# VectorE's copy of an output accumulator placed ahead of a chunk's product in a gated feed-forward

## The chip, the cores and the metric

The kernel runs on one core of a Trainium2 chip. The metric is device time in microseconds (us), the median of several runs of the same program. Lower is better. The profile is of one further execution, whose own time is given beside its span.

## The reference, cut to what matters

The program is two transformer layers on 4096 tokens of width 256: cross attention, a routed feed-forward with 16 experts, a second cross attention, and a dense gated feed-forward. The change lies in the last of these alone:

```python
x = x + _L1_ffn_ref(_layernorm(x, axis=-1), w_gate, w_up, w_down)

def _L1_ffn_ref(x, w_gate, w_up, w_down):      # weights: integers times 1/127
    gate = jnp.einsum('bsd,hd->bsh', x, wg)    # hidden width 768
    up = jnp.einsum('bsd,hd->bsh', x, wu)
    h = jax.nn.silu(gate) * up
    return jnp.einsum('bsh,dh->bsd', h, wd)
```

## The kernel before

The function is `gated_ffn`. The 4096 tokens are worked in eight units of 512 tokens (`U`), and the hidden width in six chunks of 128 (`HC`). Values are kept as a sum of two 16-bit halves, a high and a low one, and multiplied as such.

Each engine runs its own program of steps, `step(u, b, n, g, d)`, with u from -1 to 8. A step overlaps three units: `n` normalises and transposes unit u+1, `g` makes the gate and up projections of unit u and their product, `d` makes the down projection of unit u-1 and stores it. Steps 1 to 6 do all three. Step 7 has no `n`, step 8 has only `d`. Steps 1 to 6 are three turns of a loop over two steps.

The engines pass work by semaphores, and each engine takes its instructions strictly in the order written. In a full step these orders are:

- TensorE: G0, G1, Y0, G2, Y1, G3, Y2, G4, Y3, T, G5. G*j* (L2122) are the eight matmuls of chunk j into `ps_g[:, j % 2]`. Y*t* (L2131) are the twelve matmuls of the down projection of 128 tokens into `ps_y[:, t % 2]`. T (L2140) are the 16 transposes of the next unit into `ps_x`.
- VectorE: product 0, statistics, product 1, xn, product 2, copy 0, product 3, copy 1, product 4, copy 2, xlo, product 5, copy 3. Product *j* (L2070) writes `hf[:, j % 2]` from the up accumulator and the activation `sg`. xn (L2083, four instructions) is the normalised input. Copy *t* (L2095) scales Y*t*'s accumulator, adds the residual `xres` and writes `yout`. xlo (L2066) evicts the low half of the transposes.
- ScalarE: silu *j* (L2023) writes `sg` from the gate accumulator. High *j* (L2029) is the 16-bit rounding of product j. At j = 2 the high half of xn (`xs[:, 0]`, L2035) comes ahead of silu 2. At j = 5 xhi (L2038) comes ahead of silu 5.
- GpSimd: low *j* (L1996) is product j less its high half. After low 0 come the two instructions that make `rstd` (L2005, L2007). After low 1 comes the low half of xn (`xs[:, 1]`, L2011), which T needs.
- SyncE issues the loads of `xin` and `xres` and the store of `yout`.

Two accumulators of the down projection are in use in turn, so Y*t* waits for copy *t*-2:

```python
pe.wait_ge(out_done, c1 + 4 * (u - 1) + j - 2)          # ahead of Y(j-1)
pe.wait_ge(hf_done, c1 + 6 * u + j - 1)                 # ahead of Gj: product j-2
dve.wait_ge(hlo_done, c1 + 6 * u + j - 1)               # ahead of product j: low j-2
```

G0 of the next unit waits for xhi and xlo, and Y0 for low 5 of the step before.

Of the kernel before, what the change touches and what calls it, by code (L numbers as in the profile page):

```python
# [7 lines left out]
ALU = mybir.AluOpType  # L8
# [10 lines left out]
D = 256  # L19
# [1870 lines left out]
def gated_ffn(nc, tile_bank, fw, x_in, x_out):  # L1890
# [7 lines left out]
    S = float(np.float32(1.0 / 127.0))  # L1898
    WSCALE = FEED_SCALE
    HSCALE = 2.0 ** -4  # L1900
    with ExitStack() as ctx:
        def sb(name, shape, dt=F32):
            return ctx.enter_context(nc.sbuf_tensor(f"ff_{name}", shape, dt))

        def sem(name):
            return tile_bank.again()
# [3 lines left out]
        ps_y = ctx.enter_context(nc.psum_tensor("ff_ps_y", [P, 2, U], F32))  # L1910
# [4 lines left out]
        xres = sb("xres", [P, 2, QT, D])  # L1915
# [5 lines left out]
        yout = sb("yout", [P, 2, QT, D])  # L1921
# [4 lines left out]
        c1 = CREDIT  # L1926
        res_loaded = [sem("res_loaded0"), sem("res_loaded1")]
# [4 lines left out]
        stored = [sem("stored0"), sem("stored1")]  # L1932
# [7 lines left out]
        def start(eng, sems):  # L1940
            for s in sems:
                eng.sem_inc(s, CREDIT)

        def run_units(eng, step):

            step(-1, 1, True, False, False)
            step(0, 0, True, True, False)
            with eng.Fori(0, UN // 2 - 1) as r:
                step(r * 2 + 1, 1, True, True, True)
                step(r * 2 + 2, 0, True, True, True)  # L1950
            step(UN - 1, 1, False, True, True)
            step(UN, 0, False, False, True)

        with nc.Block(no_gpsimd_drain=True) as block:
            @block.sync
            def _(sp):
                def step(u, b, more, here, d):
                    if more:

                        sp.wait_ge(xn_done, c1 + 4 * (u + 1))  # L1960
                        sp.dma_start(xin[:, b], x_in(u + 2)).then_inc(x_loaded[b], 16)
                    if here:

                        sp.wait_ge(out_done, c1 + 4 * (u - 1))
                        sp.dma_start(xres[:, b], x_in(u)).then_inc(res_loaded[b], 16)
                    if d:
                        sp.wait_ge(out_done, c1 + 4 * u)
                        sp.dma_start(x_out(u - 1), yout[:, 1 - b]).then_inc(stored[1 - b], 16)

                for b in range(2):  # L1970
                    sp.dma_start(xin[:, b], x_in(b)).then_inc(x_loaded[b], 16)
                    sp.sem_inc(stored[b], 16)
                step(0, 0, True, True, False)
                with sp.Fori(0, UN // 2 - 2) as r:
                    step(r * 2 + 1, 1, True, True, True)
                    step(r * 2 + 2, 0, True, True, True)
                step(UN - 3, 1, True, True, True)
                step(UN - 2, 0, False, True, True)
                step(UN - 1, 1, False, True, True)
                step(UN, 0, False, False, True)  # L1980
                for b in range(2):
                    sp.wait_ge(stored[b], 16 + 16 * (UN // 2))
# [65 lines left out]
            @block.vector  # L2048
            def _(dve):
                start(dve, counters["dve"])  # L2050
                nc.vector.memset(ones[:], 1.0).then_inc(flagged, 1)
                dve.wait_ge(fw.summed, FEED_PARTS)
                nc.vector.reduce_max(largest[:], fw.lows[:], AX_X).then_inc(flagged, 1)
                dve.wait_ge(flagged, 2)
                nc.vector.tensor_scalar(largest[:], largest[:], 0.0, None, ALU.is_gt).then_inc(flagged, 1)
                dve.wait_ge(counted, 1)
                nc.vector.tensor_scalar(count[:], ps_y[0:1, 0, 0:1], 1.0, None, ALU.min).then_inc(flagged, 1)
                dve.wait_ge(flagged, 4)
                nc.vector.tensor_copy(any_low[:], count[:]).then_inc(flagged, 1)

                def step(u, b, n, g, d):
                    m = u + 1
                    for j in range(HC):
                        if n and j == 5:
                            dve.wait_ge(xt_done, c1 + m + 1)
                            nc.vector.tensor_copy(xlo[:, 1 - b], ps_x[:, 1]).then_inc(xlo_done, 1)  # L2066
                        if g:
                            dve.wait_ge(sg_done, c1 + 6 * u + j + 1)
                            dve.wait_ge(hlo_done, c1 + 6 * u + j - 1)
                            nc.vector.scalar_tensor_tensor(hf[:, j % 2], ps_g[:, j % 2, 1], S * HSCALE / WSCALE, sg[:, j % 2], ALU.mult, ALU.mult).then_inc(hf_done, 1)  # L2070
                        if n and j == 0:
                            dve.wait_ge(x_loaded[1 - b], (m - (1 - b)) * 8 + 16)
                            for q in range(QT):
                                nc.vector.bn_stats(stats[:, q], xin[:, 1 - b, q]).then_inc(stats_done, 1)  # L2074
                            for q in range(QT):
                                dve.wait_ge(stats_done, c1 + 4 * m + 1 + q)
                                dve.sem_inc(apart, 1)
                                nc.vector.bn_aggr(mv[:, q], stats[:, q]).then_inc(mv_done, 1)
                        if n and j == 1:
                            dve.wait_ge(rstd_done, c1 + m + 1)  # L2080
                            dve.wait_ge(xsl_done, c1 + m)
                            for q in range(QT):
                                nc.vector.tensor_scalar(xn[:, q], xin[:, 1 - b, q], mv[:, q, 0:1], rstd[:, q:q + 1],  # L2083
                                                        ALU.subtract, ALU.mult).then_inc(xn_done, 1)
                        if d and j >= 2:
                            t = j - 2
                            dve.wait_ge(y_done, c1 + 4 * (u - 1) + t + 1)
                            if t == 0:
                                dve.wait_ge(res_loaded[1 - b], (u - 1 - (1 - b)) * 8 + 16)
                                if isinstance(u, int):  # L2090
                                    if (u - 1) // 2 > 0:
                                        dve.wait_ge(stored[1 - b], 16 + 16 * ((u - 1) // 2))
                                else:
                                    dve.wait_ge(stored[1 - b], 16 + (u - 1 - (1 - b)) * 8)
                            nc.vector.scalar_tensor_tensor(yout[:, 1 - b, t], ps_y[:, t % 2, 0:D], S / (HSCALE * WSCALE), xres[:, 1 - b, t],  # L2095
                                                           ALU.mult, ALU.add).then_inc(out_done, 1)
                run_units(dve, step)

            @block.tensor
# [197 lines left out]
```

## Time and profile before

| | us |
|---|---|
| median of 3 runs | 1435.01 (1433.81 to 1439.51) |
| the profiled execution's own time | 1433.08 |
| its span, first to last instruction | 1431.3 |
| the feed-forward's full steps 1 to 6, transposes to transposes | 18.47 and 18.62 each, in turn |
| busy over the span: TensorE, VectorE, ScalarE, GpSimd | 1130.1, 984.6, 728.9, 809.1 |

The profile gives for each instruction its start and its duration on its engine, and for the idle time ahead of it the engine and line that released it. Matmuls are pipelined, so the duration of one is longer than the distance to the next. "PEclk" is the granted clock of TensorE as a share of 2.4 GHz.

### The profile page before, as it was taken

To read this page: it belongs to the slowest core of one execution; us is meant where nothing else is said; L and a number is where in the kernel's file an instruction comes from. 1 tells how busy PE (TensorE), PEld (TensorE's weight loads), DVE (VectorE), ACT (ScalarE), POOL (GpSimd) and SP (SyncE) were. 2 spreads that over 40 slices of the span, in tenths; PEclk is the share of its full clock that TensorE was granted. 3 is DMA by queue.
4 is the path that set the end of the run, shared out by engine and by line. 5 is a ranking of instruction groups with operands and counts; after the bars stand their busy time and mean duration, and the time that the engine had idled before them with its cause. 6 is when DMAs were issued, how large, how long until landed. Compare 5 with 4: busy or idle time off the path is not lost. (4 is left out here: it accounts for less than half of the span.)

```text
span 1431.3 us, 34843 instructions
## 1 busy us (share of the span) xinstructions
PE 1130.1 (79%) x10915; PEld 854.2 (60%) x10916; DVE 984.6 (69%) x2344; ACT 728.9 (51%) x1395; POOL 809.1 (57%) x917
## 2 busy tenths in 40 slices
PE   5877989999970288899999993455888888649997
PEld 3455666666640177779999993334666666425554
DVE  7755878888741299788888885566888887234452
ACT  3577667676750145445555552214656666424442
POOL 4445365756566456667777764457777760035553
PEclk8898999999995599999999997657999999869999
DMA  7443452332110346543334363543675541121221
GB/s 209 106 118 96 111 92 73 87 83 58 43 46 9 87 154 165 91 128 121 121 119 123 118 166 101 126 122 92 176 195 149 140 118 55 31 89 46 88 73 60
DMA packets 139526, 149.66 MB, mean 105 GB/s; under 512 B 39888, under 2 KB 114640, under 8 KB 139352
## 3 DMA queue, kind: packets, MB, share of 16 engines
q1 hardware_dynamic: 112672, 97.51, 23.9%
q0 software_dynamic: 17920, 37.84, 11.2%
q10 hardware_dynamic: 8800, 12.59, 3.2%
q8 instruction: 76, 1.25, 0.4%
q14 instruction: 58, 0.48, 0.2%
HBM read 83.90 MB, written 38.40 MB: 85 GB/s over the span
## 5 line engine op out<-in xcount | busy, mean ns | idle before, releaser
L582 ACT ACTIVATE l_pt<-l_ps_t 128x512 f32<-128x512 f32 (+1 forms) x512 | 244.9, 494 | 207.7 <-PE l_ps_t L1300 203.5
L925 DVE TENSOR_REDUCE l_mx<-l_ps_s 128x2 f32<-128x512 f32 (+1 forms) x512 | 276.3, 551 | 97.3 <-PE l_ps_s L1178 93.9
L1781 PE MATMUL cp_ps_g<-cp_xt,ro_wexp 128*128 128x256 f16 x1920 | 229.7, 278 | 11.2 <-ACT cp_xt L1711 9.2
L1781 PEld LDWEIGHTS cp_ps_g<-cp_xt,ro_wexp 128*128 x1920 | 186.9, 100 | 37.7 <-issue 13.4
L1617 POOL DMA_INDIRECT cp_rows<-moe_rows,cp_now x160 | 163.8, 1024 | 74.5 <-DVE cp_now L1670 35.3
L464 POOL DMA_INDIRECT l_picked<-expert_rows,ah_slots x128 | 132.9, 1038 | 46.9 <-issue 38.7
L535 POOL DMA_INDIRECT row_tokens<-l_token_id,ro_pos x128 | 125.9, 984 | 42.5 <-issue 42.3
L1622 POOL TENSOR_TENSOR cp_a_lo<-cp_act_f,cp_a_hi 128x512 f16<-128x512 f32 x80 | 93.4, 1168 | 64.1 <-ACT cp_a_hi L1750 61.4
L1742 ACT ACTIVATE cp_sg<-cp_gate 128x512 f32<-128x512 f32 x80 | 50.4, 630 | 145.3 <-DVE cp_gate L1676 145.3
L1178 PE MATMUL l_ps_s<-ro_wexp 96*128 96x256 f16 x512 | 104.3, 289 | 20.9 <-DVE l_mx L925 8.5
L1792 PE MATMUL cp_ps_y<-ro_wexp,cp_a_hi 128*128 x640 | 110.2, 274 | 4.0 <-POOL cp_a_lo L1622 2.4
L1300 PE MATMUL l_ps_t<-ro_wexp 100*128 100x256 f16 x512 | 101.0, 280 | 13.6 <-ACT l_pt L582 12.9
L1996 POOL TENSOR_TENSOR ff_hlo<-ff_hf,ff_hhi 128x512 f16<-128x512 f32 x48 | 55.2, 1158 | 74.0 <-ACT ff_hhi L2029 74.0
L1676 DVE TENSOR_SCALAR cp_gate<-cp_ps_g,ex_g_bias 128x256 f32<-128x256 f32 x160 | 69.9, 478 | 32.5 <-PE cp_ps_g L1781 30.9
L1178 PE MATMUL l_ps_s<-l_ks,l_qs 104*128 104x128 f16 x512 | 71.7, 230 | 24.6 <-DVE l_mx L925 15.9
L1711 ACT COPY cp_xt<-cp_ps_x 128x1024 f16<-128x1024 f16 x80 | 80.4, 1005 | 20.7 <-PE cp_ps_x L1766 15.8
L1792 PE MATMUL cp_ps_y<-ro_wexp,cp_a_lo 128*128 x320 | 87.7, 274 | 0.0
L2070 DVE SCALAR_TENSOR_TENSOR ff_hf<-ff_ps_g,ff_sg 128x512 f32<-128x512 f32 x48 | 33.2, 692 | 65.3 <-ACT ff_sg L2023 56.9
L1300 PE MATMUL l_ps_t<-l_qs,l_ks 108*128 108x128 f16 x512 | 70.5, 224 | 7.3 <-ACT l_pt L582 7.0
L1178 PEld LDWEIGHTS l_ps_s<-ro_wexp 96*128 96x128 f16 x512 | 46.1, 103 | 44.2 <-DVE l_mx L925 21.5
L1792 PEld LDWEIGHTS cp_ps_y<-ro_wexp,cp_a_hi 128*128 128x128 f16 x640 | 62.7, 98 | 16.1 <-issue 7.4
L1750 ACT CAST cp_a_hi<-cp_act_f 128x512 f16<-128x512 f32 x80 | 49.4, 618 | 39.6 <-DVE cp_act_f L1685 39.6
(271 smaller groups left out, 2795.6 us busy)
## 6 DMA issues: line engine op xcount, KB each, us to landing
expert_rows<-cp_yout SPq DMA_DIRECT2D x80, 256.0 KB
x<-l_yout SPq DMA_DIRECT2D x64, 128.0 KB
ro_wexp<-l_nat SPq DMA_DIRECT2D x96, 64.0 KB
ro_wexp<-l_nat SPq DMA_DIRECT2D x48, 128.0 KB
l_ks<-l_nat SPq DMA_DIRECT2D x96, 64.0 KB
l_qs<-l_nat SPq DMA_DIRECT2D x48, 128.0 KB
ro_raw<-in_gate_up ACTq DMA_DIRECT2D x10, 512.0 KB, 6.3
l_cin<-in_ctxT SPq DMA_DIRECT2D x16, 256.0 KB, 4.6
```

Source lines behind the costliest of these rows:

```text
L464: nc.gpsimd.indirect_dma_start(picked[:, n % 2, q, k], None, y_rows, bass.IndirectOffsetOnAxis(ap=slots[:, n * QT + q, k:k + 1], axis=0)). ...
L535: nc.gpsimd.indirect_dma_start(route.table, bass.IndirectOffsetOnAxis(ap=route.pos[:, t, k:k + 1], axis=0), token_id[:, t:t + 1], None).th ...
L582: nc.scalar.activation(pt[:, h % 8], ps_t[:, at % 2, :, 0:span], ACT.Exp).then_inc(exp_done, 1)
L925: nc.vector.reduce_max(mx[:, n % 2, :, 8 * (k % 2) + k // 2], ps_s[:, at % 2, :, 0:span], AX_X).then_inc(max_done, 1)
L1178: last = nc.tensor.matmul(ps_s[:, at % 2, q, 0:span], qs[0:rows_s, n % KQ, h // 2, q * P:q * P + P], ks[0:rows_s, n % KQ, 8 * (h % 2) + h ...
L1300: last = nc.tensor.matmul(ps_t[:, at % 2, kt, 0:span], ks[0:rows_t, u % KQ, key_head, kt * P:kt * P + P], qs[0:rows_t, u % KQ, h // 2, see ...
L1617: nc.gpsimd.indirect_dma_start(rows[:, n, h], None, route.rows_dram[:, :], bass.IndirectOffsetOnAxis(ap=now[:, n, h:h + 1], axis=0)).then_ ...
L1622: nc.gpsimd.tensor_tensor(a_lo[:, b], act_f[:, b], a_hi[:, b], ALU.subtract).then_inc(alo_done, 1)
L1676: nc.vector.tensor_scalar(gate[:, b, m], ps_g[:, b, m], g_bias[:, bass.ds(e, 1), m], LIMIT * WS, ALU.add, ALU.min).then_inc(gate_done, 1)
L1711: nc.scalar.copy(xt[:, b], ps_x[:, b]).then_inc(xt_copied, 1)
L1781: last = nc.tensor.matmul(ps_g[:, b, m], route.wexp[:, bass.ds(e, 1), cols:cols + P].rearrange("p o n -> p (o n)"), xt[:, b, part, c], sta ...
L1792: last = nc.tensor.matmul(ps_y[:, b, h], a[:, b, c, h * P:h * P + P], route.wexp[:, bass.ds(e, 1), cols:cols + D].rearrange("p o n -> p (o ...
```

## The change

In VectorE's step, the copy of an output accumulator into `yout`, with its waits, moves from behind the product (and the normalisation) of the same j to ahead of the product. VectorE's order in a full step becomes: product 0, statistics, product 1, xn, copy 0, product 2, copy 1, product 3, copy 2, product 4, xlo, copy 3, product 5. No instruction is added or removed, and no other engine's program is touched.

```diff
                         if n and j == 5:
                             dve.wait_ge(xt_done, c1 + m + 1)
                             nc.vector.tensor_copy(xlo[:, 1 - b], ps_x[:, 1]).then_inc(xlo_done, 1)
+                        if d and j >= 2:
+                            t = j - 2
+                            dve.wait_ge(y_done, c1 + 4 * (u - 1) + t + 1)
+                            if t == 0:
+                                dve.wait_ge(res_loaded[1 - b], (u - 1 - (1 - b)) * 8 + 16)
+                                if isinstance(u, int):
+                                    if (u - 1) // 2 > 0:
+                                        dve.wait_ge(stored[1 - b], 16 + 16 * ((u - 1) // 2))
+                                else:
+                                    dve.wait_ge(stored[1 - b], 16 + (u - 1 - (1 - b)) * 8)
+                            nc.vector.scalar_tensor_tensor(yout[:, 1 - b, t], ps_y[:, t % 2, 0:D], S / (HSCALE * WSCALE), xres[:, 1 - b, t],
+                                                           ALU.mult, ALU.add).then_inc(out_done, 1)
                         if g:
                             dve.wait_ge(sg_done, c1 + 6 * u + j + 1)
                             dve.wait_ge(hlo_done, c1 + 6 * u + j - 1)
...
-                        if d and j >= 2:
-                            t = j - 2
...
```

## Rows read from the trace of the kernel before

**Rows 1.** Stretches of the feed-forward: length, busy time by engine, granted clock, DMA

```profile
1341.95:1360.42 18.47, 16.83 (x114) 10.12 (x112) 9.19 (x24) 8.49 (x14) 10.19 (x9) 1.00 0.27 85
...
1397.51:1410.00 12.49, 12.39 (x83) 7.14 (x81) 4.73 (x9) 5.44 (x10) 5.75 (x5) 1.00 0.29 85
...
1419.60:1431.30 11.70, 7.08 (x48) 5.40 (x48) 1.70 (x4) 0.00 (x0) 0.05 (x1) 0.81 0.21 70
```

**Rows 2.** Waits from 1300 to 1432: us in total, times, longest

```profile
PE ff_ps_y L2131 <- DVE ff_yout L2095: 9.2, 6, 1.6
```

**Rows 3.** TensorE in steps 3 and 4: start, duration, idle before and releaser

```profile
1341.95 1.06 PE L2140 MATMUL ff_ps_x<-ff_ident,ff_xs 128*128 128x128 f16 x16
...
1348.37 0.28 PE L2131 MATMUL ff_ps_y<-fw_wd,ff_hhi 128*128 128x256 f16 x1 [0.18 <-POOL ff_hlo L1996]
...
1354.23 0.38 PE L2122 MATMUL ff_ps_g<-ff_xlo,fw_wu 128*128 128x512 f16 x1
1356.07 0.28 PE L2131 MATMUL ff_ps_y<-fw_wd,ff_hhi 128*128 128x256 f16 x1 [1.46 <-DVE ff_yout L2095]
...
1357.39 0.38 PE L2122 MATMUL ff_ps_g<-ff_xhi,fw_wg 128*128 128x512 f16 x1
...
1359.12 0.27 PE L2131 MATMUL ff_ps_y<-fw_wd,ff_hhi 128*128 128x256 f16 x1
1360.43 1.06 PE L2140 MATMUL ff_ps_x<-ff_ident,ff_xs 128*128 128x128 f16 x16
...
1363.05 0.38 PE L2122 MATMUL ff_ps_g<-ff_xhi,fw_wg 128*128 128x512 f16 x1
```

**Rows 4.** VectorE in step 4, from xn to product 5

```profile
1352.00 1.39 DVE L2083 TENSOR_SCALAR ff_xn<-ff_xin,ff_mv,ff_rstd 128x256 f32<-128x256 f32 x4 [1.60 <-POOL ff_rstd L2007]
1354.99 0.69 DVE L2070 SCALAR_TENSOR_TENSOR ff_hf<-ff_ps_g,ff_sg 128x512 f32<-128x512 f32 x1 [1.61 <-ACT ff_sg L2023]
1355.60 0.41 DVE L2095 SCALAR_TENSOR_TENSOR ff_yout<-ff_ps_y,ff_xres 128x256 f32<-128x256 f32 x1
1356.80 0.69 DVE L2070 SCALAR_TENSOR_TENSOR ff_hf<-ff_ps_g,ff_sg 128x512 f32<-128x512 f32 x1 [0.79 <-POOL ff_hlo L1996]
...
1360.01 0.69 DVE L2070 SCALAR_TENSOR_TENSOR ff_hf<-ff_ps_g,ff_sg 128x512 f32<-128x512 f32 x1 [2.18 <-ACT ff_sg L2023]
...
1361.52 0.69 DVE L2066 COPY ff_xlo<-ff_ps_x 128x1024 f16<-128x1024 f16 x1 [0.49 <-PE ff_ps_x L2140]
1363.88 0.69 DVE L2070 SCALAR_TENSOR_TENSOR ff_hf<-ff_ps_g,ff_sg 128x512 f32<-128x512 f32 x1 [1.66 <-ACT ff_sg L2023]
```

**Rows 5.** ScalarE in step 4

```profile
1353.42 1.04 ACT L2035 CAST ff_xs<-ff_xn 128x1024 f16<-128x1024 f32 x1 [4.01 <-DVE ff_xn L2083]
1354.37 0.59 ACT L2023 ACTIVATE ff_sg<-ff_ps_g 128x512 f32<-128x512 f32 x1
```

**Rows 6.** GpSimd in steps 3 and 4

```profile
1338.18 2.13 POOL L2011 TENSOR_TENSOR ff_xs<-ff_xn,ff_xs 128x1024 f16<-128x1024 f32 x1
...
1345.95 2.28 POOL L1996 TENSOR_TENSOR ff_hlo<-ff_hf,ff_hhi 128x512 f16<-128x512 f32 x2 [2.77 <-ACT ff_hhi L2029]
...
1355.54 1.16 POOL L1996 TENSOR_TENSOR ff_hlo<-ff_hf,ff_hhi 128x512 f16<-128x512 f32 x1 [3.58 <-ACT ff_hhi L2029]
1356.66 2.13 POOL L2011 TENSOR_TENSOR ff_xs<-ff_xn,ff_xs 128x1024 f16<-128x1024 f32 x1
1358.75 1.16 POOL L1996 TENSOR_TENSOR ff_hlo<-ff_hf,ff_hhi 128x512 f16<-128x512 f32 x1
```

**Rows 7.** The page's DMA issues: count, size, median us from issue to landing

```profile
ff_xres<-x SPq DMA_DIRECT2D x8, 512.0 KB, 5.1
```

**Rows 8.** TensorE in steps 7 and 8: Y2 of step 7, Y0 of step 8

```profile
1409.93 0.27 PE L2131 MATMUL ff_ps_y<-fw_wd,ff_hhi 128*128 128x256 f16 x1
...
1419.95 0.42 PE L2131 MATMUL ff_ps_y<-fw_wd,ff_hhi 128*128 128x256 f16 x1
...
1423.35 0.27 PE L2131 MATMUL ff_ps_y<-fw_wd,ff_hhi 128*128 128x256 f16 x1
```

More of the change, by code:

```diff
@@ L2084, in step @@
                                                         ALU.subtract, ALU.mult).then_inc(xn_done, 1)
-                        if d and j >= 2:
-                            t = j - 2
[L2087 to L2096, printed above, removed]
                 run_units(dve, step)
```

## The prediction

> **What bounds the stretch that is touched.** I looked first at the stretches. In a full step of the feed-forward TensorE is busy 16.83 of 18.47 us, at a granted clock of 1.00, which is its 2.4 GHz level [rows 1]. The other engines are near half. So TensorE is almost the bound, and the question is what its last 1.6 us wait for. The table of waits answers it: 9.2 us in all, six times, at most 1.6 each, TensorE waits with a down projection for a copy of VectorE [rows 2]. Six is the number of full steps. The third view was the order in time of step 4. G3's last matmul starts at 1354.23. Eight matmuls of G4 take 1.73 us (1357.39 to 1359.12), 0.216 each, so Y2 could start at 1354.44. It starts at 1356.07, released by L2095 [rows 3]. The gap in starts is 1.63 us. The profile writes 1.46 because it counts from a matmul's modelled end.
>
> Then I followed the release back. Y2 uses Y0's accumulator again and so needs copy 0. Copy 0 runs at 1355.60, straight behind product 2 at 1354.99 [rows 4]. Product 2 waits for silu 2 (1354.37), which stands on ScalarE behind the 1.04 us conversion of xn, which waits for xn to end at 1353.39 [rows 4, 5]. None of this is needed for copy 0. Y0 started at 1348.37, and twelve such matmuls take 1.32 us (1356.07 to 1357.39), so its accumulator was complete near 1349.7 [rows 3]. The copy is held for four microseconds by its place in VectorE's order alone, and TensorE pays 1.63 of them.
>
> **The change, part by part.** Nothing is added or removed. Four copies of 0.41 us per step change places with products of 0.69 us. I worked one step through with the new order.
>
> Copy 0 follows xn. It runs from about 1353.4 to 1353.8. Product 2 starts at 1354.99 as before, since 1.61 us of idle time lie ahead of it and 0.41 fit in [rows 4]. Without that cover it would cost 0.41 per step. Y2 starts at its slot, 1354.44.
>
> G4 would follow 1.32 later, at 1355.76. It also needs product 2, which ends at 1355.68. For the handover from an engine to TensorE I take 0.14 us: low 5 of step 3, the second of a pair, ended at 1348.23 and Y0 started at 1348.37 [rows 3, 6]. So G4 starts at 1355.82 instead of 1357.39, and Y3 at 1357.55. Y3 needs copy 1, which now follows product 2 directly, 1355.60 to 1356.01, and is in time. TensorE reaches T at 1357.55 + 1.31 = 1358.86.
>
> T has another condition, the low half of xn from GpSimd: 1356.66 + 2.13 = 1358.79 [rows 6], with 0.14 added 1358.93. This wait is the one that ends last now. T was at 1360.43 [rows 3], so it moves by 1.50 us. In step 3 the same sum gives 1338.18 + 2.13 + 0.14 = 1340.45 against 1341.95 [rows 3, 6], again 1.50. GpSimd's part does not move against the step's beginning. Low 1 waits for high 1, behind silu 2, which no copy touches.
>
> Then I asked whether the 1.50 us survive to the next step. Product 4 does not move: it stands at 1360.01, and low 2 ends at 1358.75 + 1.16 = 1359.91 [rows 4, 6]. xlo could run 1.09 us behind T (1361.52 against 1360.43), at 1360.02, but has to stand behind product 4. Two instructions of VectorE behind a product start 0.61 apart (1354.99, 1355.60), so xlo starts at 1360.62 and ends at 1361.31, with the handover 1361.45. G0 of the next step had started 2.62 us behind T (1363.05 against 1360.43 [rows 3]), which is now 1361.55. xlo is in time by 0.10 us. That is the thinnest margin of the sum. Copy 2 falls behind product 3, where copy 1 was. Copy 3 stands at about 1361.2 to 1361.6, ahead of product 5, which moves from 1363.88 to 1362.38, so it has cover too. From T on, G5, G0, G1, silu 1, high 0, low 0, rstd, xn and the low half of xn follow each other as before, so each full step becomes 1.50 us shorter: 16.97 and 17.12 instead of 18.47 and 18.62. TensorE's own work of 16.83 us per step [rows 1] allows no more than 1.64.
>
> The waits that move with copy 0 are for the residual's load and for an old store. The load is issued one step earlier and lands 5.1 us after its issue [rows 7]. The copy is asked for 2.2 us sooner out of a step of 17, so this costs nothing. Each load in a queue has 1.5 us less, with more than 10 to spare. SyncE's store of a unit, which waits for copy 3, is at most moved forward.
>
> Step 7 has no normalisation. There Y2 starts at 1409.93 with no wait [rows 8], and TensorE is busy 12.39 of 12.49 us around it [rows 1], so I count nothing. Step 8 has no products. Its order does not change.
>
> Sum: 6 x 1.50 = 9.0 us. The profiled execution took 1433.08 us, 1.8 more than its span and 1.9 less than the median. It would take 1424.1, its span would be 1422.3, and the median 1435.0 - 9.0 = **1426.0 us**, 0.63% less.
>
> **The bounds.** Above, TensorE's own work allows 6 x 1.64 = 9.8 us. Below, if the handover from product 2 to G4, for which I have no row, were 0.3 instead of 0.14, T would be at 1359.02 and the gain 1.41 per step, 8.5 in all. The clock at the end is a bound of its own. Step 8 begins with TensorE idle, and its matmuls start 0.21 us apart from 1419.95 to 1423.35, sixteen of them, with durations of 0.42, where 0.27 stands afterwards; the granted clock over the stretch is 0.81, so it was at 1.2 GHz for a part [rows 1, 8]. At 0.11 apart these sixteen would take 1.7 us less. If the other 32 ran at 1.2 GHz too, they would take 3.3 us more. I take no change. The Trainium skill has the rule for it, in "TensorE: Matmul & The Clock Gate", section on the HAM clock gate: the throttled level is the default, and activity releases it. The trace agrees in that the clock rises inside step 8 after a stretch of matmuls. By that rule the denser full steps would lose no clock, and only the place where it rises in step 8 may move.
>
> **The rivals.**
>
> *The wait comes back in part.* xlo has 0.10 us of margin and G4 is bound within 0.06 by product 2. If xlo ended up to 0.75 later, for instance because it did not follow product 4 at once, G0 would take half the gain back: 6 x 0.75 = 4.5 us, 1430.5. For it: both margins are smaller than the spread of handovers. Against: each delay counts only in the part that exceeds its margin. 0.07.
>
> *The end loses clock.* As above, all of step 8 at 1.2 GHz: 9.0 - 3.3 = 5.7 us gained, 1429.3. For it: the clock is already down at its start. Against: it rose there after 3.4 us of matmuls, and their order is the same. 0.06.
>
> *GpSimd was the bound all along.* Then TensorE's gap would only move from Y2 to T, and nothing changes: 1435. For it: low 1, the low half of xn and low 2 run back to back from 1355.54 to 1359.91 [rows 6], and product 3 waits for low 1 [rows 4]. Against: T starts 1.64 us after its input from GpSimd is ready. 0.08.
>
> *Slower: the copies stand in the products' way.* A copy ahead of a product delays it by 0.41 us wherever the product's inputs are ready when the copy starts. With 28 copies in steps 1 to 7, that is 11.5 us at most, 1446.5. It decides where the idle time ahead of a product is under 0.41. The rows have 1.61, 0.79, 2.18 and 1.66 us there [rows 4]. A copy can't hold a product by its own wait either, since Y*t* comes ahead of G*t+2* on TensorE, and silu *t+2* comes behind G*t+2*. 0.03.
>
> My forecast has the remaining 0.76.
>
> **Range and chances.** A difference under about 0.5%, 7.2 us, can't be told from no change with this kernel's spread. The forecast's own range, with the end's clock at its better level and a microsecond or two of spread, is 1423 to 1428. With the first two rivals the range is 1423 to 1430.5, which leaves out somewhat over 1 in 10. Faster by over 0.5%: the forecast, less a little for its thin distance to the bound, 0.75. Within: 0.22. Slower: 0.03.
>
> **What would show it.** In the changed kernel's profile the row of waits of Y for L2095 should be nearly empty. Full steps from T to T should be 17.0 and 17.1 us. T should be released by GpSimd's L2011, about 0.1 us behind its end. G4 should start within 0.2 us of product 2's end. The idle time ahead of product 2 should be split, with copy 0 between xn and it. xlo should directly follow product 4, and G5 and G0 should follow each other without a gap. It is wrong if T to T stays above 18, if a product starts later against silu or low than before, or if the loss of clock at the end is over 3 us more.

## The result, and the profile after

The changed kernel takes 1423.91 us (median of 21 runs, 1417.53 to 1432.53), the kernel before 1433.81 (21 runs beside them, 1428.07 to 1439.56). The ratio is 0.9935, with a 95% interval of 0.9916 to 0.9954. By the ratio that is 9.3 us less, between 6.6 and 12.0. The forecast was 9.0 us less, a median of 1426.0 in a range of 1423 to 1430.5. The gain is 0.65%, between 0.46 and 0.84%. So it is clear of zero, but its lower end lies a little under the 0.5% that the forecast named. An interval of 5.4 us can't tell one mechanism from another that costs a microsecond or two. That is read from the traces.

The profiled executions differ by more, 14.4 us in span (1431.3 and 1416.9). So the first thing to read is where. From the start of step 1's product 0 to the end of the last copy, the time went from 135.59 us (1291.66 to 1427.25) to 126.23 us (1286.66 to 1412.89), 9.4 us less. The other 5.0 lie ahead of it, in code that is the same in both, and aren't the change's doing. The ranges above show that single runs of one kernel differ by more than that.

Two full steps by stretches, from transposes to transposes, and step 8 (length, busy time of TensorE, weight load, VectorE, ScalarE, GpSimd, granted clock, DMA):

```profile
1315.26:1332.40 17.14, 17.00 (x114) 9.97 (x113) 9.10 (x23) 8.50 (x14) 10.14 (x10) 1.00 0.29 92
1332.40:1349.38 16.98, 16.89 (x113) 9.96 (x112) 9.10 (x23) 8.51 (x14) 10.14 (x10) 1.00 0.29 93
...
1405.60:1416.90 11.30, 6.73 (x48) 5.27 (x48) 1.70 (x4) 0.00 (x0) 0.05 (x1) 0.80 0.15 49
```

The steps are 17.14 and 16.98 long, against 18.62 and 18.47 [rows 1], and TensorE is listed as busy in nearly all of it. Busy time counts each matmul to its modelled end, so a gap of 0.1 to 0.2 us between two of them doesn't show in it. The waits of TensorE from 1285 to 1417 of the changed kernel (PEld is the weight load ahead of a matmul):

```profile
PEld ff_ps_y L2131 <- POOL ff_hlo L1996: 4.6, 2, 4.0
PE ff_ps_y L2131 <- POOL ff_hlo L1996: 3.7, 2, 3.5
PEld ff_ps_y L2131 <- issue: 3.6, 6, 0.7
PEld ff_ps_g L2122 <- issue: 2.2, 6, 0.4
...
PEld ff_ps_g L2122 <- DVE ff_hf L2082: 1.8, 8, 0.3
PEld ff_ps_x L2140 <- POOL ff_xs L2011: 1.1, 6, 0.2
```

The row of 9.2 us for the copies [rows 2] is gone. In its place stand three short ones, six to eight times each: G4 for product 2, T for GpSimd's low half, G0 with nothing named. A fourth, the row of 3.6 us, isn't new. It is Y0, which waits for low 5 in every full step:

```profile
1302.29 2.28 POOL L1996 TENSOR_TENSOR ff_hlo<-ff_hf,ff_hhi 128x512 f16<-128x512 f32 x2 [1.83 <-ACT ff_hhi L2029]
```

```profile
1304.23 0.38 PE L2122 MATMUL ff_ps_g<-ff_xlo,fw_wu 128*128 128x512 f16 x1
1304.70 0.28 PE L2131 MATMUL ff_ps_y<-fw_wd,ff_hhi 128*128 128x256 f16 x1
```

Low 5 is the second of the pair and ends at 1304.57. Y0 starts 0.13 us later. Without the wait it would have started 0.22 us behind G1's last matmul, at 1304.45, so the wait costs 0.25 us. In step 4 of the kernel before it cost 0.34 (1347.81 to 1348.37, less the same 0.22).

VectorE, GpSimd and TensorE in step 2, in order of time on each (the moved lines changed the numbers: products are L2082 now, copies L2077, xn L2095):

```profile
1308.41 1.38 DVE L2095 TENSOR_SCALAR ff_xn<-ff_xin,ff_mv,ff_rstd 128x256 f32<-128x256 f32 x4 [1.67 <-POOL ff_rstd L2007]
1309.71 0.42 DVE L2077 SCALAR_TENSOR_TENSOR ff_yout<-ff_ps_y,ff_xres 128x256 f32<-128x256 f32 x1
1311.40 0.69 DVE L2082 SCALAR_TENSOR_TENSOR ff_hf<-ff_ps_g,ff_sg 128x512 f32<-128x512 f32 x1 [1.27 <-ACT ff_sg L2023]
1312.01 0.41 DVE L2077 SCALAR_TENSOR_TENSOR ff_yout<-ff_ps_y,ff_xres 128x256 f32<-128x256 f32 x1
1313.57 0.69 DVE L2082 SCALAR_TENSOR_TENSOR ff_hf<-ff_ps_g,ff_sg 128x512 f32<-128x512 f32 x1 [1.14 <-POOL ff_hlo L1996]
...
1316.43 0.69 DVE L2082 SCALAR_TENSOR_TENSOR ff_hf<-ff_ps_g,ff_sg 128x512 f32<-128x512 f32 x1 [1.84 <-POOL ff_hlo L1996]
1317.04 0.68 DVE L2066 COPY ff_xlo<-ff_ps_x 128x1024 f16<-128x1024 f16 x1
1317.63 0.41 DVE L2077 SCALAR_TENSOR_TENSOR ff_yout<-ff_ps_y,ff_xres 128x256 f32<-128x256 f32 x1
1318.72 0.69 DVE L2082 SCALAR_TENSOR_TENSOR ff_hf<-ff_ps_g,ff_sg 128x512 f32<-128x512 f32 x1 [0.68 <-ACT ff_sg L2023]
```

```profile
1311.95 1.16 POOL L1996 TENSOR_TENSOR ff_hlo<-ff_hf,ff_hhi 128x512 f16<-128x512 f32 x1 [3.58 <-ACT ff_hhi L2029]
1313.07 2.14 POOL L2011 TENSOR_TENSOR ff_xs<-ff_xn,ff_xs 128x1024 f16<-128x1024 f32 x1
```

```profile
1310.78 0.27 PE L2131 MATMUL ff_ps_y<-fw_wd,ff_hhi 128*128 128x256 f16 x1
...
1312.15 0.39 PE L2122 MATMUL ff_ps_g<-ff_xhi,fw_wg 128*128 128x512 f16 x1
...
1313.89 0.27 PE L2131 MATMUL ff_ps_y<-fw_wd,ff_hhi 128*128 128x256 f16 x1
...
1315.26 1.07 PE L2140 MATMUL ff_ps_x<-ff_ident,ff_xs 128*128 128x128 f16 x16
1316.17 0.38 PE L2122 MATMUL ff_ps_g<-ff_xhi,fw_wg 128*128 128x512 f16 x1
...
1317.96 0.39 PE L2122 MATMUL ff_ps_g<-ff_xhi,fw_wg 128*128 128x512 f16 x1
```

Copy 0 stands between xn and product 2, and product 2 still waits 1.27 us for silu 2 behind it, where it waited 1.61 [rows 4]. The copy takes 0.34 us out of the idle time. Y2 (1310.78) has no wait. G4 starts 0.06 us behind product 2's end (1311.40 + 0.69), T 0.05 behind the low half's (1313.07 + 2.14). xlo follows product 4 at once and ends at 1317.72, and G0 starts at 1317.96.

One row isn't as it was. Product 3 starts 0.46 us behind low 1's end here (1311.95 + 1.16 = 1313.11), where it was 0.10 in the kernel before (1356.70 to 1356.80). In steps 4 and 6 it is 0.21, in the odd steps still 0.11. What holds it isn't named by the profile. It costs nothing: product 4 still starts 0.11 us behind low 2, and the next user of product 3, G5, stands behind T.

### The profile page after: what moved, and what is told of

The parts are those of the page before. It is cut to its first block and busy times, and to the rows that moved or that the text cites. A ratio compares the mean times of both kernels' runs of the same rounds, so it can differ in the third digit from the quotient of the medians.

```text
span 1416.9 us, 34843 instructions
## 1 busy us (share of the span) xinstructions
PE 1127.2 (80%) x10915; PEld 854.1 (60%) x10916; DVE 984.1 (69%) x2344; ACT 728.9 (51%) x1395; POOL 809.7 (57%) x917
## 5 line engine op out<-in xcount | busy, mean ns | idle before, releaser
L2082 DVE SCALAR_TENSOR_TENSOR ff_hf<-ff_ps_g,ff_sg 128x512 f32<-128x512 f32 x48 | 33.2, 692 | 59.1 <-ACT ff_sg L2023 40.0
```

## The experiments

Each kernel was timed against the kernel before on the same chip, the first four together (before: 1430.24) and the last three together (before: 1430.67). A ratio's interval reaches some 3 to 4 us to each side, so differences of 2 us are read from the profile: the distance from one full step to the next, taken at GpSimd's low half of xn (L2011) or at T.

**Copy 0 alone ahead.**

The diffs are against the changed kernel. The second condition stands where the copies stood before, behind the product.

```diff
-                        if d and j >= 2:
+                        if d and j == 2:
...
+                        if d and j > 2:
```

> Copy 0 alone goes ahead of its product (product 2); copies 1 to 3 stay behind products 3 to 5 as in the kernel before. Theory (TensorE is paid back at Y2 by copy 0 and must then not meet copy 1 at Y3): Y2 follows G3 without a wait, but Y3 now waits for copy 1, which stands behind product 3 and ends about 0.3 us after Y3's slot; T to T about 17.25 to 17.4 us, 6.8 to 7.4 us gained in all. Rival A (copy 0's place is the whole effect): T to T 17.0 and 17.1, 9 us gained. Rival B (GpSimd bounds the step): T to T 18.5, nothing gained.

Measured: ratio 0.9951 (0.9926 to 0.9977), 7.0 us less. GpSimd's low half, start to start, is 17.31 and 17.45 us apart:

```profile
1300.04 2.13 POOL L2011 TENSOR_TENSOR ff_xs<-ff_xn,ff_xs 128x1024 f16<-128x1024 f32 x1
1317.35 2.13 POOL L2011 TENSOR_TENSOR ff_xs<-ff_xn,ff_xs 128x1024 f16<-128x1024 f32 x1
1334.80 2.13 POOL L2011 TENSOR_TENSOR ff_xs<-ff_xn,ff_xs 128x1024 f16<-128x1024 f32 x1
```

And Y3 waits for copy 1 (TensorE, the first matmul of Y3):

```profile
1318.57 0.28 PE L2143 MATMUL ff_ps_y<-fw_wd,ff_hhi 128*128 128x256 f16 x1 [0.24 <-DVE ff_yout L2107]
```

This is the theory's case. Copy 0 brings 1.16 us of the 1.48 per step. The other 0.32 comes with copies 1 to 3. By the rows it is copy 1's: with Y2 freed, Y3 runs into that copy and starts 0.40 us behind its place. Copy 1 alone behind copy 0 wasn't run. Both rivals fall.

**Copies 1 to 3 ahead, copy 0 behind.** The diff is the same with the conditions exchanged.

> Copies 1 to 3 go ahead of their products, copy 0 stays behind product 2. Theory: Y2 still waits 1.6 us for copy 0, T to T stays at 18.47 and 18.62, 0 us gained. Rival (each copy that is moved forward brings its part): three quarters of the gain, T to T about 17.4, 7 us.

Measured: ratio 1.0000 (0.9976 to 1.0025). The low halves start at 1296.24, 1314.71 and 1333.32, 18.47 and 18.61 apart, and Y2 waits as before:

```profile
1314.12 0.28 PE L2143 MATMUL ff_ps_y<-fw_wd,ff_hhi 128*128 128x256 f16 x1 [1.46 <-DVE ff_yout L2107]
```

Three of four copies moved without copy 0 bring nothing that the steps show. Together they are worth 0.3 us per step once copy 0 has moved.

**Copy 3 between product 4 and xlo.**

The copy goes ahead of the eviction at j = 5:

```diff
+                        if d and j >= 2:
...
                         if n and j == 5:
                             dve.wait_ge(xt_done, c1 + m + 1)
                             nc.vector.tensor_copy(xlo[:, 1 - b], ps_x[:, 1]).then_inc(xlo_done, 1)
-                        if d and j >= 2:
...
```

> The changed kernel with copy 3 between product 4 and xlo, instead of behind xlo. Theory (xlo behind product 4 has no margin against G0): xlo starts 0.35 to 0.4 us later, G0 starts as much later, T to T about 17.35 and 17.5, 2.0 to 2.4 us of the gain lost. Rival (G0 has cover, T is the only bound): T to T unchanged at 17.0 and 17.1.

Measured: ratio 0.9944 (0.9920 to 0.9967); the steps are 17.31 and 17.45 us, 0.32 longer than in the changed kernel, so 1.9 us lost over six. On VectorE, then on TensorE:

```profile
1318.00 0.69 DVE L2082 SCALAR_TENSOR_TENSOR ff_hf<-ff_ps_g,ff_sg 128x512 f32<-128x512 f32 x1 [1.83 <-POOL ff_hlo L1996]
1318.61 0.41 DVE L2074 SCALAR_TENSOR_TENSOR ff_yout<-ff_ps_y,ff_xres 128x256 f32<-128x256 f32 x1
1318.94 0.68 DVE L2078 COPY ff_xlo<-ff_ps_x 128x1024 f16<-128x1024 f16 x1
```

```profile
1319.86 0.39 PE L2122 MATMUL ff_ps_g<-ff_xhi,fw_wg 128*128 128x512 f16 x1 [0.24 <-DVE ff_xlo L2078]
```

The copy pushes xlo by 0.33 us and G0 with it. The loss is a little under the 2.0 to 2.4 us expected. So the margin of xlo was indeed used up, and a copy in the wrong place does cost its length. It also shows the slower rival's mechanism at the one place where there is no cover.

**Every copy twice.**

```diff
+                            nc.vector.scalar_tensor_tensor(spare[:, 1 - b, t], ps_y[:, t % 2, 0:D], S / (HSCALE * WSCALE), xres[:, 1 - b, t],
+                                                           ALU.mult, ALU.add)
                             nc.vector.scalar_tensor_tensor(yout[:, 1 - b, t], ps_y[:, t % 2, 0:D], S / (HSCALE * WSCALE), xres[:, 1 - b, t],
```

> The changed kernel with every copy written twice, the first time into a spare tile, both ahead of the product: 32 more instructions of 0.41 us on VectorE. Theory (the copies ahead of the products lie in VectorE's idle time): T to T unchanged at 17.0 and 17.1, total within 0.5 us of the changed kernel but for up to 1.7 us in step 8, whose four copies have no cover. Rival (a copy ahead of a product delays it): 0.41 us for each of 28, 11.5 us more than the changed kernel, T to T about 18.7.

Measured: ratio 0.9934 (0.9908 to 0.9960), the changed kernel's own ratio. The low halves start at 1301.35, 1318.33 and 1335.45, 16.98 and 17.12 apart. Of the four waits ahead of products 2 to 5 that cover copies, this is the smallest that is left:

```profile
1323.98 0.69 DVE L2085 SCALAR_TENSOR_TENSOR ff_hf<-ff_ps_g,ff_sg 128x512 f32<-128x512 f32 x1 [0.35 <-ACT ff_sg L2024]
```

In the full steps the copies are free even when there are twice as many. The slower rival (11.5 us) falls for the order that the change chose.

Step 8 has no products to cover them, and is longer in this trace: 9.17 us from low 5's end to the last copy's, where the changed kernel has 7.24. The last copy's double is 0.34 of that, and falls within the 1.7 us allowed for. The rest is the clock. From the first matmul of step 8 on, 28 have durations of 0.40 to 0.42, as at the 1.2 GHz level, against 13 of 0.38 to 0.42 in the changed kernel's trace:

```profile
1410.94 0.40 PE L2134 MATMUL ff_ps_y<-fw_wd,ff_hhi 128*128 128x256 f16 x1 [3.54 <-POOL ff_hlo L1997]
...
1416.68 0.41 PE L2134 MATMUL ff_ps_y<-fw_wd,ff_hlo 128*128 128x256 f16 x1
1416.89 0.30 PE L2134 MATMUL ff_ps_y<-fw_wd,ff_hhi 128*128 128x256 f16 x1
```

**G0's waits in another order.**

```diff
+                            pe.wait_ge(hf_done, c1 + 6 * u + j - 1)
                             if j == 0:
                                 pe.wait_ge(xhi_done, c1 + u + 1)
                                 pe.wait_ge(xlo_done, c1 + u + 1)
-
-                            pe.wait_ge(hf_done, c1 + 6 * u + j - 1)
```

> The changed kernel with TensorE's wait for product 4 placed ahead of its waits for xhi and xlo in front of G0, so that the wait for xlo is the last one. In the runs so far G0's first matmul starts 0.24 us behind xlo's end, and G4's 0.06 us behind product 2's end. Theory (the waits that come behind the one that is released are worked off one after the other): 0.24 falls to 0.06 to 0.15 us and T to T to 16.9 and 17.05. Rival (the 0.24 us belong to the first matmul behind xlo itself): nothing changes.

One run, of 1427.24 us, so there is no interval, and only the trace is read. The low halves start at 1305.18, 1322.09 and 1339.14, 16.91 and 17.05 apart, 0.07 to 0.08 less per step. G0 follows G5 at a matmul's normal distance:

```profile
1326.68 0.38 PE L2122 MATMUL ff_ps_g<-ff_xlo,fw_wu 128*128 128x512 f16 x1
1326.90 0.38 PE L2122 MATMUL ff_ps_g<-ff_xhi,fw_wg 128*128 128x512 f16 x1
```

xlo ended at 1326.72 (1326.04 + 0.68), 0.18 before G0's start, against 0.24. With the other order of waits it was on its slot, so how short the handover could be isn't seen here. That the waits are worked off one after the other fits. What the run shows is only that G0's start depends on their order.

**GpSimd's low half of xn ahead of low 1.**

```diff
                     for j in range(HC):
-                        if g:
+                        if g and not (n and j == 1):
                             low(j)
...
                             nc.gpsimd.tensor_tensor(xs[:, 1], xn[:], xs[:, 0], ALU.subtract).then_inc(xsl_done, 1)
+                            if g:
+                                low(j)
```

> The changed kernel with GpSimd's low half of xn ahead of low 1 instead of behind it, in the full steps. It was the wait that ended last ahead of T, by about 0.05 us over TensorE's own order, and it also held low 2, product 4 and so xlo. Theory: T follows Y3 with no wait, product 3 comes about 0.6 to 1 us later (covered), product 4 and xlo about 1 us earlier, G0 follows G5 without the 0.07 us wait; T to T 16.85 and 17.0, 0.6 to 0.9 us less than the changed kernel in all, which only the profile can tell. Rival (low 1 is needed sooner than the low half): product 3 holds copy 2 or G5, T to T grows to over 17.3.

Measured: ratio 0.9927 (0.9901 to 0.9954). Low halves start at 1293.54, 1310.29 and 1327.35. Two steps take 33.81 us instead of 34.12 (1296.08 to 1330.20 in the changed kernel), so 0.16 less per step and 0.9 us in six. T follows Y3 with no wait:

```profile
1313.23 0.27 PE L2133 MATMUL ff_ps_y<-fw_wd,ff_hhi 128*128 128x256 f16 x1
...
1314.54 1.06 PE L2142 MATMUL ff_ps_x<-ff_ident,ff_xs 128*128 128x128 f16 x16
1315.43 0.38 PE L2124 MATMUL ff_ps_g<-ff_xhi,fw_wg 128*128 128x512 f16 x1
```

The low half was what T waited for, but only 0.06 us ahead of TensorE's own order. What is left of a step, 16.9 us, isn't all TensorE's work. Y0 still waits for low 5, whose pair starts at 1318.54 and ends at 1320.81:

```profile
1320.40 0.38 PE L2124 MATMUL ff_ps_g<-ff_xlo,fw_wu 128*128 128x512 f16 x1
1320.95 0.28 PE L2133 MATMUL ff_ps_y<-fw_wd,ff_hhi 128*128 128x256 f16 x1 [0.17 <-POOL ff_hlo L1996]
```

That is 0.33 us behind its place, about 2 us in six steps. An estimate from distances of starts, 48 times 0.216 for G, 48 times 0.109 for Y and 0.90 for T, gives 16.5 us of work per step. No version here tried to take this wait away.

**The same, and step 8 chunk by chunk.** This looks for the best version. TensorE waits 3.54 us for low 5 ahead of step 8. Here the four down projections run side by side, each chunk behind its own low part. `acc` gives Y0 and Y1 their accumulators in `ps_y` and Y2 and Y3 two in `ps_g`, from which VectorE's copies read them.

```diff
+                        if d and not g and j == 1:
+                            pe.wait_ge(out_done, c1 + 4 * (u - 1))
+                            pe.wait_ge(hf_done, c1 + 6 * (u - 1) + 5)
+                            for c in range(HC):
+                                pe.wait_ge(hlo_done, c1 + 6 * (u - 1) + c + 1)
+                                for t in range(QT):
+                                    for k, (a, x) in enumerate(products):
+                                        last = nc.tensor.matmul(acc(t, g), (hhi, hlo)[x][:, 1 - b, c, t * P:t * P + P], wd[:, a, c],
+                                                                start=c == 0 and k == 0, stop=c == HC - 1 and k == len(products) - 1)
```

> The kernel with GpSimd's low half first, and step 8 done in another order: the four down projections of the last unit go chunk by chunk into four accumulators (two of them in the gate and up accumulators, free by then), each chunk behind its own low part, instead of one after the other behind low 5. Theory: 40 of the 48 matmuls run in TensorE's 3.5 us of idle time ahead of low 5's end, the clock stays at its 2.4 GHz level, and behind low 5 remain 8 matmuls and four copies, about 2.7 us instead of 7.2; 4 to 5 us less than the changed kernel in all, 13 to 14 less than the kernel before. Rival (the matmuls on the earlier chunks run at 1.2 GHz, since TensorE is idle in between): 1 to 2 us less of that.

Measured: 1414.32 us against 1430.67, ratio 0.9889 (0.9861 to 0.9917). Low 5 ends at 1404.02 and the last copy at 1406.57, 2.55 us later, where the changed kernel needs 7.24 (1405.65 to 1412.89). The matmuls of step 8 keep 0.11 us apart and durations of 0.27, from the first to the last of 48:

```profile
1400.37 0.27 PE L2136 MATMUL ff_ps_y<-fw_wd,ff_hhi 128*128 128x256 f16 x1
...
1405.50 0.27 PE L2136 MATMUL ff_ps_g<-fw_wd,ff_hlo 128*128 128x256 f16 x1
```

In the changed kernel the same step starts on durations of 0.39 and 0.42. The rival's half clock on the early chunks didn't come. The 48 matmuls run without a gap, and 14 of them, not the expected 8, start behind low 5's end. So the end hangs on TensorE now, and no longer on low 5.

By its median and its trace this version is the fastest of all. Against the kernel before, the end gives 5.0 us (7.59 to 2.55), GpSimd's order 0.9 and the copies' places 8.9, together 14.9. That is inside the interval of its ratio (11.9 to 19.9 us) and a little over the 13 to 14 expected.

A version in which Y2 has an accumulator of its own and the copies stay behind the products wasn't tried.

## Why the prediction was right, and the term that missed

**The wait and its cause.** Right. Y2 waited for copy 0 and copy 0 for its place alone. Copy 0 moved alone brings 1.16 us per step, the others without it bring 0, and all four 1.48.

**How far T moves.** Predicted 1.50 us, steps of 16.97 and 17.12. Measured 16.98 and 17.14. GpSimd's low half ends last ahead of T, as said. That the steps agree to 0.02 us is in part luck, as the next point shows.

**The handover of 0.14 us.** The total hides that this term missed, in both directions. It was taken from low 5 and Y0 and used for three handovers. G4 follows product 2 after 0.06 us and T follows the low half after 0.05, so T came 0.08 sooner than reckoned. G0 follows xlo after 0.24, so it came 0.07 late: T to G0 is 2.70 us where it was 2.62. The two cancel. The 0.10 us of margin for xlo was none, and the clause that G5 and G0 would follow each other without a gap was wrong by 0.07 us. Even low 5 and Y0 aren't one figure: 0.14 and 0.13 us in full steps, 0.05 in step 8 (1405.65 to 1405.70). The order of G0's waits and the place of copy 3 both showed that G0 was bound there.

**The cover of the copies.** Right. Products 2 to 5 keep 1.27, 1.14, 1.84 and 0.68 us of idle time ahead of them in step 2, and doubled copies change nothing in the full steps. But one sign of being wrong that the prediction named did show: product 3 starts later against low 1, by 0.36 us in step 2 and 0.11 in steps 4 and 6. It had cover, so no time was lost, and its cause stays open.

**The upper bound.** The 16.83 us of "TensorE's own work" is busy time, which still holds the gap ahead of Y0 in part. By the distances of starts the work is nearer 16.5, so 9.8 us wasn't a true bound on the gain. The forecast itself did not use it.

**Step 7, step 8 and the clock.** Step 7 gave nothing, as said. Step 8 went from 7.59 us behind low 5's end (1419.66 to 1427.25) to 7.24 (1405.65 to 1412.89). The steps are 6 x 1.49 = 8.9 us and the end gives 0.35, together 9.3 of the 9.4 found between the traces. But the 0.35 can't be put down to the change. Its size is that of four matmuls fewer at the 1.2 GHz level, 13 with durations over 0.3 us instead of 17. The other traces, whose TensorE does step 8 in the same order, have 7.59 us (copy 0 alone), 7.60 (copies 1 to 3, and copy 3 ahead of xlo), 7.55 (low half first), 7.47 (order of waits) and 9.17 (doubled copies). So where the clock rises differs from run to run, by up to 15 matmuls or 1.6 us. The forecast took no change there. The 8.9 us of the steps are what the change gives, and the rival of a clock lost at the end was closer than this one trace shows.

**The rivals.** None came true in the changed kernel. "In part" was the nearest: its cause, xlo without margin, was there and cost 0.07 us per step, not 0.75.

## What to carry to other kernels

Look at what an in-order engine does between the moment an input is ready and the instruction that uses it. If another engine waits for that instruction, its place in the order can be worth the whole wait (here 1.5 us of the 1.6), and the instructions that it passes lose nothing while their idle time is longer than it is. After freeing one wait, place the next instruction of the same kind too: here copies 1 to 3 were worth nothing alone and a fifth of the gain behind copy 0. A margin smaller than the spread of handovers (0.05 to 0.24 us here) should be counted as none. Where two traces are compared, take out first what differs ahead of the changed code, and a stretch whose clock rises at another place.

## What the runs showed of the hardware

The time from the end of an instruction to TensorE's next matmul isn't one figure: 0.05 to 0.06 us behind product 2 and the low half, 0.13 to 0.14 behind low 5 in full steps, 0.24 behind xlo. G0 stands behind three waits, the middle one of which was the last to be met, and exchanging their order took 0.07 to 0.08 us off each step shown. In step 8, after 3.54 us without a matmul, TensorE ran 13 to 28 of its 48 matmuls 0.21 us apart, at the 1.2 GHz level, and the others 0.11 apart. Filled with matmuls, the same stretch kept 0.11 throughout. Two 256-element copies of VectorE that follow each other start 0.33 to 0.35 us apart though each is listed with 0.41, as where the copies are doubled:

```profile
1319.08 0.41 DVE L2078 SCALAR_TENSOR_TENSOR ff_spare<-ff_ps_y,ff_xres 128x256 f32<-128x256 f32 x1
1319.41 0.41 DVE L2080 SCALAR_TENSOR_TENSOR ff_yout<-ff_ps_y,ff_xres 128x256 f32<-128x256 f32 x1
```
